# Routing-slot arithmetic on VectorE: 13 short steps inside pair 1 in place of one linked run between pairs 0 and 1

**Profiler page.** The page is one execution under the profiler, slowest core; times in us unless marked ns, Lnnn a source line. Parts: engine busy times, 40 slices in busy tenths (PEclk is TensorE's granted clock), DMA queues, the critical chain, the costliest instruction groups (busy, mean ns, idle before and its releaser), DMA issues.

```text
span 1840.6 us, 43623 instructions; the slowest of 8 cores (1833.6 to 1840.6 us)
## 1 busy us (share of the span) xinstructions
PE 1667.7 (91%) x15711; PEld 948.7 (52%) x15784; DVE 845.8 (46%) x1554; ACT 1328.7 (72%) x1508; POOL 339.0 (18%) x357
## 2 busy tenths in 40 slices
PE   3779998999999999999999988889799999999992
PEld 3554554554554554554554543334666666666651
DVE  5752453443443444443443443148315455565454
ACT  3659998999999999999999999977533332333210
POOL 3211000000010000000000000001314344444342
PEclk9989999999999999999999999999999999999996
DMA  8735444445554454454444447637855655556411
GB/s 226 211 68 87 82 76 70 71 74 95 91 99 72 82 88 70 70 87 70 70 71 70 71 93 168 153 58 263 291 192 196 218 188 181 193 182 206 161 53 52
DMA packets 49314, 226.24 MB, mean 123 GB/s; under 512 B 7632, under 2 KB 8272, under 8 KB 46800
## 3 DMA queue, kind: packets, MB, share of 16 engines
q0 software_dynamic: 20160, 120.08, 33.8%
q1 hardware_dynamic: 28368, 102.84, 17.3%
q10 hardware_dynamic: 576, 0.45, 0.1%
HBM read 286.25 MB, written 97.52 MB: 209 GB/s over the span
## 4 chain that ended last, share of the span: by engine, by line
PE 83%; issue 6%; DVE 4%; ACT 4%; DMA 2%; DVEq 0%; SPq 0%; POOL 0%; ACTq 0%; POOLq 0%
PE accAB L954 23%; PE sc L943 14%; PE zp L734 14%; PE yp L747 11%; PE fb L836 8%; PE fb L841 5%; PE yp L1040 3%; ACT P L1180 3%; PE fb L851 1%; DMA xt<-xseq 1%; PE fb L794 1%; PE fb L801 1%; PE tp L901 1%; ACT xnf L1145 1%; DMA xg<-xseq,idxg 1%
## 5 line engine op out<-in xcount | busy, mean ns | idle before, releaser
L1180 ACT ACTIVATE P<-sc,tiny 128x1024 bf16<-128x1024 f32 x1024 | 1059.5, 1124 | 29.6 <-PE sc L943 25.7
L954 PE MATMUL accAB<-P,V 64*128 64x512 bf16 x4096 | 626.2, 377 | 10.1 <-DVE stAB L1478 4.7
L943 PE MATMUL sc<-QT,KT 64*128 64x512 bf16 x2048 | 403.9, 378 | 53.9 <-issue 24.4
L734 PE MATMUL zp<-xeT,w1r 128*128 128x288 bf16 x2048 | 289.6, 287 | 9.7 <-ACT hT L1087 9.7
L1087 ACT ACTIVATE hT<-zp,small 128x288 bf16<-128x288 f32 (+2 forms) x256 | 120.1, 470 | 239.1 <-PE zp L734 235.2
L954 PEld LDWEIGHTS accAB<-P,V 64*128 64x128 bf16 x4096 | 224.8, 93 | 113.3 <-issue 38.0
L943 PEld LDWEIGHTS sc<-QT,KT 64*128 64x128 bf16 x2048 | 123.5, 93 | 278.5 <-issue 250.4
L747 PE MATMUL yp<-wo,hT 128*128 128x512 bf16 x1032 | 263.2, 379 | 2.9
L734 PEld LDWEIGHTS zp<-xeT,w1r 128*128 128x128 bf16 x2048 | 200.7, 98 | 103.3 <-issue 10.3
L661 POOL DMA_DIRECT2D w1bf<-w_c x128 | 63.1, 493 | 885.7 <-ACT P L1180 885.7
L836 PE MATMUL fb<-xnT,wqkv 64*128 64x512 bf16 x1344 | 214.5, 377 | 3.3 <-DVE QT L1319 0.6
(11 more groups left out here) (152 smaller groups left out, 1297.9 us busy)
## 6 DMA issues: line engine op xcount, KB each, us to landing
w1bf<-w_c POOLq DMA_DIRECT2D x128, 512.0 KB, 5.5
w1r<-w1bf SPq DMA_DIRECT2D x128, 512.0 KB, 4.5
xt<-xseq SPq DMA_DIRECT2D x32, 512.0 KB, 8.2
wo2bf<-wo_c POOLq DMA_DIRECT2D x16, 512.0 KB, 5.8
wo<-wo2bf SPq DMA_DIRECT2D x16, 512.0 KB, 5.3
res_scr<-rt SPq DMA_DIRECT2D x16, 512.0 KB, 3.3
xn_scr<-xnf POOLq DMA_DIRECT2D x16, 256.0 KB, 8.4
wqkv<-wq_c POOLq DMA_DIRECT2D x8, 256.0 KB, 7.7
```

Source lines behind the costliest of these rows:

```text
L734: ins = te.matmul(zp[z % 2][:, 0:CAP], w1r[k % 8][:, kc * 256 + (ic % 2) * 128:kc * 256 + (ic % 2 + 1) * 128], xeT[:, kc * XR + lo:kc * XR ...
L943: ins = te.matmul(sc[n % 2][:, h * 512:(h + 1) * 512], KT[g % 2][h * 64:(h + 1) * 64, c * 128:(c + 1) * 128], QT[g % 2][h * 64:(h + 1) * 6 ...
L954: return te.matmul(acc[h][:, :], V[(n // 128) % 2][lo:lo + 64, c * 192 + h * 64:c * 192 + h * 64 + 128], P[n % 6][lo:lo + 64, h * 512:(h + ...
L1180: se.activation(out=P[n % 6][:, :], in_=sc[n % 2][:, :], func=AF.Exp, bias=negm[g % 2][:, :], scale=0.125).then_inc(s_P, 1)
```

**Old kernel.**

| what | value |
|---|---|
| median of 3 runs (lowest to highest) | 1842.24 us (1840.74 to 1843.32) |
| span of the profiled execution (slowest core, 6) | 1840.6 us; the page gives no separate time for it |
| spans of the 8 cores | 1833.6 to 1840.6 us |
| TensorE busy | 1667.7 us (91%) |
| ScalarE busy | 1328.7 us (72%) |
| VectorE busy | 845.8 us (46%) |
| exponentials L1180, x1024 | 1059.5 us busy, 29.6 us idle before them |
| chain that ended last | PE 83%, issue 6%, DVE 4%, ACT 4% |

**Computes.**

```python
x = L0_attn_x                                   # (4, 4096, 1024)
xn = _layernorm(x)
x = x + _L0_attn_ref(xn, ...) + _L0_ffn_ref(xn, ...)

def _L0_attn_ref(x, Wq, bq, Wk, bk, Wv, bv, Wo, bo):     # 16 heads of 64
    Q, K, V = proj(Wq, bq), proj(Wk, bk), proj(Wv, bv)
    attn = softmax(Q @ K.T / 8)
    out = relu((attn @ V) @ Wo + bo)
    return (out - mu) * rsqrt(var + EPS)

def _L0_ffn_ref(x, Wr, W1, b1, Wo, bo, gamma, beta):     # 8 experts, top 1
    expert_idx = argmax(softmax(x @ Wr.T))
    inter = gelu(x @ W1[e] + b1[e])  for the token's expert e
    y = inter @ Wo + bo + x
    return (y - mu) * rsqrt(var + LN_EPS) * gamma + beta
```

**Modification.** The arithmetic of `slots` is cut into 13 steps. In the kernel before, all of it ran in one go right behind the copy of `RT`, each operation linked to the one before it by a semaphore. Now step s stands at attention step 128 + 32*(s//4) + 23 + 2*(s%4): steps 151, 153, 155, 157, 183 to 189, 215 to 221 and 247, all in pair 1. Within these, the counting of passes (`cmx`, `cnp`, `npi`) is joined to the steps of `dsel` and loses its links. `link` is the helper that lets VectorE wait for its own operation.

```diff
-            def slots():
-
-                f = idx[1][("RT", 0)]
-                ve.wait_ge(s_E, out_ve[f])
-                ve.wait_ge(s_ms, 4)
-                ve.wait_ge(s_oh, 1)
...
-                for k in range(1, NPASS):
+            def slots(step):
+
+                if step == 0:
+                    ve.wait_ge(s_E, out_ve[idx[1][("RT", 0)]])
+                    ve.wait_ge(s_ms, 4)
+                    ve.wait_ge(s_oh, 1)
+                    link(ve.tensor_tensor_scan(out=cum[:, :], data0=smask[:, :], data1=pc[:, 128:256],
+                                               initial=0.0, op0=ALU.mult, op1=ALU.add))
+                    link(ve.tensor_tensor(out=rk[:, :], in0=cum[:, :], in1=pc[:, 128:256], op=ALU.subtract))
+                elif step == 1:
+                    link(ve.tensor_tensor(out=rk[:, :], in0=rk[:, :], in1=pc[:, 0:128], op=ALU.add))
+                    link(ve.tensor_tensor(out=rk[:, :], in0=rk[:, :], in1=oh[:, :], op=ALU.mult))
+                    ve.memset(cnp[:, :], 1.0)
+                elif step == 2:
+                    ve.tensor_reduce(out=cmx[:, :], in_=total, axis=AX, op=ALU.max)
+                    link(ve.tensor_reduce(out=rsel[:, :], in_=rv, axis=AX, op=ALU.add))
...
+                elif step <= 3 + NPASS - 1:
+                    k = step - 3
+                    ve.scalar_tensor_tensor(out=cnp[:, :], in0=cmx[:, :], scalar=float(CAP * k),
+                                            in1=cnp[:, :], op0=ALU.is_gt, op1=ALU.add)
                     link(ve.tensor_scalar(out=lm[:, :], in0=rsel[:, :], scalar1=float(CAP * k),
                                           scalar2=float(NSLOT - CAP), op0=ALU.is_gt, op1=ALU.mult))
                     link(ve.tensor_tensor(out=dsel[:, :], in0=dsel[:, :], in1=lm[:, :], op=ALU.add))
...
+                elif step == 11:
+                    ve.tensor_copy(out=npi[:, :], in_=cnp[:, :])
...
+                    ve.sem_inc(s_dst, 1)
...
+            slots_at = {128 + 32 * (s // 4) + 23 + 2 * (s % 4): s for s in range(13)}
...
                     divide(q - 1, steps_at[c])
+                if n in slots_at:
+                    slots(slots_at[n])
...
-                        if key == ("RT", 0):
-                            slots()
```

More of the change, by code:

```diff
@@ new lines, in _ @@
+            r3 = rk[:, :].rearrange("p (e t) -> p e t", t=16)
+            rv = rk[:, :].rearrange("p (e t) -> p t e", t=16)
+            o3 = oh[:, :].rearrange("p (e t) -> p e t", t=16)
+            total = cum[:, :].rearrange("p (e t) -> p e t", t=16)[:, :, 15]
+            def slots(step):
[13 more added lines that the diff above has]
+                    link(ve.tensor_reduce(out=rsel[:, :], in_=rv, axis=AX, op=ALU.add))
+                    link(ve.tensor_tensor(out=r3, in0=o3,
+                                          in1=ecol[:, :].unsqueeze(2).to_broadcast([128, 8, 16]),
+                                          op=ALU.mult))
+                elif step == 3:
+                    link(ve.tensor_reduce(out=dsel[:, :], in_=rv, axis=AX, op=ALU.add))
+                    link(ve.tensor_tensor(out=dsel[:, :], in0=dsel[:, :], in1=rsel[:, :], op=ALU.add))
+                elif step <= 3 + NPASS - 1:
+                    k = step - 3
+                    ve.scalar_tensor_tensor(out=cnp[:, :], in0=cmx[:, :], scalar=float(CAP * k),
+                                            in1=cnp[:, :], op0=ALU.is_gt, op1=ALU.add)
@@ L1453, in slots @@
                     link(ve.tensor_tensor(out=dsel[:, :], in0=dsel[:, :], in1=lm[:, :], op=ALU.add))
[L1454 to L1470, removed]
+                elif step == 11:
+                    ve.tensor_copy(out=npi[:, :], in_=cnp[:, :])
+                    link(ve.tensor_scalar(out=lm[:, :], in0=dsel[:, :], scalar1=1.0 / 128,
+                                          scalar2=0.5 / 256 + 0.5, op0=ALU.mult, op1=ALU.add))
+                    link(ve.tensor_scalar(out=sblk[:, :], in0=lm[:, :], scalar1=8388608.0, scalar2=None,
+                                          op0=ALU.add))
+                else:
+                    link(ve.tensor_scalar(out=sblk[:, :], in0=sblk[:, :], scalar1=8388609.0, scalar2=None,
+                                          op0=ALU.subtract))
+                    link(ve.scalar_tensor_tensor(out=srow[:, :], in0=sblk[:, :], scalar=-128.0,
+                                                 in1=dsel[:, :], op0=ALU.mult, op1=ALU.add))
+                    ve.sem_inc(s_dst, 1)
             def drain(q):
```

**After the run.** New time over old: 0.9932, so faster.

The kernel after takes 1835.62 us (median of 14 runs), the kernel before 1846.18 us in 14 runs beside it: ratio 0.9932, 95% interval 0.9906 to 0.9959, which is some 12.5 us less. By these the kernel before took 1843.79 us (19 runs) and the kernel after, beside them, 1835.65 us (8 runs): 8.1 us less. The mean span of all cores fell from 1837.70 to 1830.49 us, by 7.2 us.

What follows compares the result with a forecast made beforehand. The prediction took ScalarE's exponentials to bound attention: at most 7.49 us could return at the first boundary, some 0.5 us was taken off, and nothing added for the steps, so 1842.24 - 7.0 = 1835.2 us, range 1833.0 to 1838.2 us.

Steps and rivals of the forecast that it cites:

- In attention ScalarE sets the pace.: Attention stretch: ScalarE runs exponentials back to back and TensorE waits for it, except at the change from pair 0 to 1.
- The accumulator copy stands behind the arithmetic on VectorE, and that wait is what the change removes.: Pair 0 to 1: copy waits behind slot arithmetic until 280.17 us; TensorE's 4.70 us idle time was to go.
- ScalarE's pace prices it: at most 74.89 - 67.40 = 7.49 us.: Two exponential groups at the first boundary against the same two at the next; 7.49 us is the most recoverable.
- slower matmuls behind the stall: TensorE just behind its idle time at the first boundary; included with that idle time in the 7.49 us.
- The steps cost nothing in pair 1, since VectorE's gaps there are waits for TensorE.: Inside pair 1: pieces of about a microsecond or less fit VectorE's gaps, such as 8.18 us; nothing added.
- The way to the other side that the prediction named: Pair 1: steps delay bank or key-square copies, about 0.9 us at 13 places, for about 1847 us; slower: chance 0.03.
- About 0.5 us less, for a boundary that isn't quite like the others.: First boundary: some 0.5 us taken off the recoverable time, in case it still differs from other boundaries.
- 1842.24 - 7.0 = 1835.2 us.: Whole kernel: nearly all the boundary gain reaches the end, 7.0 us off 1842.24; over 0.2% faster: chance 0.88.

**Why the prediction was right.**

The main cause of the measured outcome: in the kernel before, VectorE's linked slot arithmetic held the copy of pair 0's last accumulator back by 4.8 us, TensorE waited 4.70 us for that copy, and ScalarE lost 7.4 us on the slowest core and 6.3 to 6.5 us on the seven others. With the work spread over pair 1 these are back, and the kernel takes 1835.6 us.

- *In attention ScalarE sets the pace.* Right, by a narrow margin: after, in the second group of 32 exponentials of pair 1 (313.5 to 347.3 us), ScalarE is busy for 33.47 and TensorE for 32.70 of 33.80 us. TensorE has little slack to take up a wait of its own.
- *The accumulator copy stands behind the arithmetic on VectorE, and that wait is what the change removes.* Right. After, the copy waits 6.70 us for TensorE and the products behind it don't wait. With the shortened steps put back at the boundary in one go the wait was 2.77 us again and the kernel took 1840.7 us: the place is worth 5.1 us, and the fewer links 3.1 us, since they make the copy less late.
- *ScalarE's pace prices it: at most 74.89 - 67.40 = 7.49 us.* Right for the slowest core, on which it was read: the stretch of 64 exponentials takes 67.51 us after, 7.38 us less. The seven other cores, which the prediction didn't look at, got back 6.3 to 6.5 us. The price is more than TensorE's 4.70 us. The prediction put the rest down to slower matmuls behind the stall, and the runs show that share: with the shortened steps put back at the boundary all cores waited 2.75 to 2.77 us, three that kept their full clock lost 3.1 to 3.2 us, and five whose granted clock fell, on one to 0.50 (1.2 GHz of 2.4), lost 4.7 to 6.0 us. The Trainium skill says of this, in "TensorE: Matmul & The Clock Gate", section "HAM oscillation", that work behind an idle gap can start with the clock throttled again; the traces agree, 0.50 granted for the 5.3 us behind the wait of 4.70 us.
- *The steps cost nothing in pair 1, since VectorE's gaps there are waits for TensorE.* Right for these steps: the second and third groups of pair 1 take 67.97 us after and 67.96 us before. The gaps have an end, though. With the old 11.2 us run called whole inside pair 1, 8.15 us ahead of where the next key copies could start, TensorE waited 3.26 us for these copies and the kernel took 1841.2 us. The way to the other side that the prediction named exists, then; pieces of a microsecond or less are short enough not to take it.
- *About 0.5 us less, for a boundary that isn't quite like the others.* Not needed on the core it was read from: 7.38 of the 7.49 us came back.
- *1842.24 - 7.0 = 1835.2 us.* The time agrees, 1835.6 us measured, with some luck in the last digit: the later runs put the kernel before at 1843.8 us and the gain at 8.1 us, so a start that was 1.6 us too low made up for a gain that was 1.1 us too small. The ratio of all compared runs, 0.9932, means some 12.5 us, and its interval begins at 7.6 us. The boundary accounts for 6.4 us in the mean of the cores and 7.4 us on the slowest; what else the ratio holds isn't shown.

The Trainium skill's "Perfetto Trace Analysis" says, in "Optimizing Scalar/DVE Operations", that where Vector isn't saturated but causes bubbles on other engines, breaking up instructions may let work complete sooner. This case agrees, with VectorE 46% busy and a bubble of 4.70 us. The size of the pieces wasn't decisive in itself: seven of the steps in one go at the boundary, 5.2 us, left the time at 1835.9 us.

**What to carry to other kernels.**

Work on an engine that isn't the bottleneck is priced by how far its end lies beyond the moment at which the next thing that the bottleneck waits for could start, and not by its length: at one and the same place 11.2 us of it cost ScalarE 6.3 to 7.4 us, 9.3 us cost 3.1 to 6.0 us, and 5.2 us cost nothing. The price is more than the overrun where TensorE's clock falls behind the wait. Look for the gap ahead of such a copy in the engine's timeline, and keep each piece shorter than the gap that it stands in. A long piece moved into a gap that is too small only moves the wait.

**What the runs showed of the hardware.**

- Behind one and the same wait the granted clock fell on some cores and stayed at 1.00 on others of the same execution. With the shortened steps back at the boundary (TensorE waited 2.75 to 2.77 us) it fell on 5 of 8 cores, with the old run moved whole into pair 1 (3.25 to 3.27 us) on 7, and in the kernel before (4.69 to 4.71 us) on all 8. Over the 6 us behind the wait the fallen cores had 0.51 to 0.76. In the first of these kernels the fall cost 1.5 to 2.8 us on top of the 3.1 to 3.2 us that the wait itself cost.
- A small VectorE operation without a link to the one behind it took little. In the kernel after, the counting step `cnp` started at 331.69 us and the next operation at 331.77 us, 0.08 us later. In the kernel before, seven of the same counting steps, each linked to the next, took 1.85 us (276.70 to 278.55 us), 0.26 us each. Ten operations lost their links; at 0.18 us each that is an estimate of 1.8 us, close to the step from 11.2 us to 9.3 us of work.
